# A graph layer's last product in groups of 512, 384 and 458 nodes, the middle one turned round

### Which function is being tuned?

```python
h = jnp.maximum(_layernorm(x, axis=-1), 0.0)

def adjacent_mat(adj):
    adj = adj + jnp.eye(adj.shape[0], dtype=adj.dtype)
    deg = jnp.sum(adj, axis=1)
    dinv = jnp.where(deg > 0, deg ** (-0.5), 0.0)
    return dinv[:, None] * adj * dinv[None, :]

y = adj @ (adjacent_mat((adj + adj.T) * 0.5) @ h)
return x + y
```

### What was edited?

The output becomes two tensors: `out_n`, the first 384 nodes upright (nodes x features), and `out_t`, the other 970 nodes turned round as before; the host joins them. Stage three has three `GROUPS`: 512 nodes turned round (nodes 384 to 895), 384 nodes upright (0 to 383), 458 nodes turned round (896 to 1353). In the upright group the weights are 128 columns of the piece and the moving operand is the row of z with all 512 features; it has UB = 3 banks instead of four. The sums (OUTPUTS, MADE) count 4, 3 and 4 results. The residual comes in two DMAs, `x_res` (turned round, 970 columns) and `x_res_n` (384 rows of x), and VectorE's wait counts both. PIECE is 512, so that a ring slot grows from 1408 to 1536 columns a part, and a tile `pad` of 64 bytes stands in front of the ring. Views of the ring for stage two are cut to the 1408 columns that they use. Only counts and names change in the other places.

```diff
-    D, N = out_t.shape
+    D, TURNED = out_t.shape
+    UPRIGHT = out_n.shape[0]
+    N = TURNED + UPRIGHT
...
-    PIECE = 468
+    PIECE = 512
     PER_SLOT = 3
-    SPANS = [(c0, min(PIECE, N - c0)) for c0 in range(0, N, PIECE)]
+    UB = UPRIGHT // P
+    GROUPS = ((True, UPRIGHT, PIECE), (False, 0, UPRIGHT), (True, UPRIGHT + PIECE, TURNED - PIECE))
+    OUTPUTS = [DB if turned else UB for turned, _, _ in GROUPS]
+    MADE = [sum(OUTPUTS[:k]) for k in range(len(GROUPS) + 1)]
...
-        x_res = at("x_res", [P, DB, N], f32, g_at)
-        y_out = at("y_out", [P, DB, N], f32, g_at + DB * N * 4)
+        x_res = at("x_res", [P, DB, TURNED], f32, g_at)
+        y_out = at("y_out", [P, DB, TURNED], f32, g_at + DB * TURNED * 4)
+        x_res_n = at("x_res_n", [P, UB, D], f32, g_at + 2 * DB * TURNED * 4)
+        y_out_n = at("y_out_n", [P, UB, D], f32, g_at + (2 * DB * TURNED + UB * D) * 4)
...
-        ring = sb("ring", [P, SLOTS, 2, NB * P], f32r)
+        sb("pad", [P, 16], f32)
+        ring = sb("ring", [P, SLOTS, 2, PER_SLOT * PIECE], f32r)
...
-        def out_bank(span, j):
-            return bank[4 * ((span + 1) % 2) + j][:, 0:SPANS[span][1]]
+        def out_bank(group, j):
+            turned, _, w = GROUPS[group]
+            return bank[4 * ((group + 1) % 2) + j][:, 0:w if turned else D]
...
             if k == FULL:
-                engine.wait_ge(out_ready, (span + 1) * DB)
+                engine.wait_ge(out_ready, MADE[group + 1])
...
             sp.dma_start(x_res[:, :, :], x_t.rearrange("(j p) n -> p j n", p=P)).then_inc(res_done, 16)
-            for c, (c0, w) in enumerate(SPANS):
-                for j in range(DB):
-                    sp.wait_ge(drained, NB + c * DB + j + 1)
-                    sp.dma_start(out_t[j * P:(j + 1) * P, c0:c0 + w], y_out[:, j, c0:c0 + w]).then_inc(out_done, 16)
-            sp.wait_ge(out_done, len(SPANS) * DB * 16)
+            sp.dma_start(x_res_n[:, :, :], x[0:UPRIGHT, :].rearrange("(b p) d -> p b d", p=P)).then_inc(res_done, 16)
+            for group, (turned, c0, w) in enumerate(GROUPS):
+                for j in range(OUTPUTS[group]):
+                    sp.wait_ge(drained, NB + MADE[group] + j + 1)
+                    if turned:
+                        t0 = c0 - UPRIGHT
+                        sp.dma_start(out_t[j * P:(j + 1) * P, t0:t0 + w],
+                                     y_out[:, j, t0:t0 + w]).then_inc(out_done, 16)
+                    else:
+                        sp.dma_start(out_n[j * P:(j + 1) * P, :], y_out_n[:, j, :]).then_inc(out_done, 16)
+            sp.wait_ge(out_done, MADE[-1] * 16)
...
-            def results(span):
-                c0, w = SPANS[span]
-                for j in range(DB):
-                    dve.wait_ge(out_ready, span * DB + j + 1)
-                    nc.vector.tensor_tensor(y_out[:, j, c0:c0 + w], out_bank(span, j), x_res[:, j, c0:c0 + w],
-                                            ALU.add).then_inc(drained, 1)
+            def results(group):
+                turned, c0, w = GROUPS[group]
+                for j in range(OUTPUTS[group]):
+                    dve.wait_ge(out_ready, MADE[group] + j + 1)
+                    if turned:
+                        t0 = c0 - UPRIGHT
+                        total, residual = y_out[:, j, t0:t0 + w], x_res[:, j, t0:t0 + w]
+                    else:
+                        total, residual = y_out_n[:, j, :], x_res_n[:, j, :]
+                    nc.vector.tensor_tensor(total, out_bank(group, j), residual, ALU.add).then_inc(drained, 1)
...
-            dve.wait_ge(res_done, 16)
+            dve.wait_ge(res_done, 32)
...
-                    last = nc.tensor.matmul(out_bank(span, j), z[0:r, k, parts[0], j * P:(j + 1) * P],
-                                            both[0:r, parts[1], 0:w], start=k == 0 and parts == (0, 0),
+                    if GROUPS[group][0]:
+                        stationary, moving = z[0:r, k, parts[0], j * P:(j + 1) * P], both[0:r, parts[1], 0:w]
+                    else:
+                        stationary, moving = both[0:r, parts[0], j * P:(j + 1) * P], z[0:r, k, parts[1], :]
+                    last = nc.tensor.matmul(out_bank(group, j), stationary, moving, start=k == 0 and parts == (0, 0),
                                             stop=k == FULL and parts == ways[-1])
...
-                    for j in range(DB):
-                        last = third(span, k, j)
+                    for j in range(OUTPUTS[group]):
+                        last = third(group, k, j)
```

More of the change, by code:

```diff
@@ L5, with graph_layer @@
 P = 128
-def graph_layer(nc: bass.Bass, x: bass.AP, A: bass.AP, AT_in: bass.AP, x_t: bass.AP, out_t: bass.AP):
+def graph_layer(nc: bass.Bass, x: bass.AP, A: bass.AP, AT_in: bass.AP, x_t: bass.AP, out_t: bass.AP, out_n: bass.AP):
     f32 = mybir.dt.float32
@@ L164, in graph_layer @@
         PIECES = PER_SLOT * SLOTS
-        NPIECES = len(SPANS) * NB
+        NPIECES = len(GROUPS) * NB
         def wait_slot(engine, c):
@@ L179, in piece @@
         def piece(q):
-            span, k = divmod(q, NB)
-            c0, w = SPANS[span]
+            group, k = divmod(q, NB)
+            _, c0, w = GROUPS[group]
             slot = (C_SECOND + q // PER_SLOT) % SLOTS
@@ L194, in wait_piece_free @@
                 return
-            span, k = divmod(q - PIECES, NB)
+            group, k = divmod(q - PIECES, NB)
             if k == FULL:
-                engine.wait_ge(out_ready, (span + 1) * DB)
+                engine.wait_ge(out_ready, MADE[group + 1])
             else:
-                engine.wait_ge(piece_used, span * FULL + k + 1)
+                engine.wait_ge(piece_used, group * FULL + k + 1)
         block = ctx.enter_context(nc.Block())
@@ L358, in head_column @@
                 wait_slot(act, c)
-                v = ring[:, c % SLOTS, 0, :].rearrange("p (k c) -> p k c", c=P)
+                v = ring[:, c % SLOTS, 0, 0:NB * P].rearrange("p (k c) -> p k c", c=P)
                 nc.scalar.copy(v[:, :, 0:cols], S_hi[:, 0:NB, c0:c0 + cols]).then_inc(heads, 1)
@@ L532, in rest_column @@
                 dve.wait_ge(heads, c + 1)
-                v = ring[:, c % SLOTS, :, :].rearrange("p t (k c) -> p t k c", c=P)
+                v = ring[:, c % SLOTS, :, 0:NB * P].rearrange("p t (k c) -> p t k c", c=P)
                 nc.vector.tensor_tensor(v[:, 1, 0:FULL, 0:cols], S_hi[:, 0:FULL, c0:c0 + cols],
@@ L608, in _ @@
                     rest_piece(q)
-            dve.wait_ge(res_done, 16)
+            dve.wait_ge(res_done, 32)
             for q in range(PIECES, NPIECES):
-                span, k = divmod(q - PIECES, NB)
+                group, k = divmod(q - PIECES, NB)
                 if k == FULL:
-                    results(span)
+                    results(group)
                 rest_piece(q)
-            results(len(SPANS) - 1)
+            results(len(GROUPS) - 1)
         @block.tensor
@@ L658, in second, with third @@
                 last.then_inc(chunk_used, 1)
-            def third(span, k, j):
-                _, _, w, both = piece(span * NB + k)
+            def third(group, k, j):
+                _, _, w, both = piece(group * NB + k)
                 ways = ((0, 0), (0, 1), (1, 0)) if k < FULL else ((0, 0), (1, 1))
@@ L680, in _ @@
             pe.wait_ge(drained, LO)
[L681 to L685, removed]
+            final = len(GROUPS) - 1
+            for group in range(len(GROUPS)):
+                for k in range(NB if group < final else K_SPLIT):
+                    pe.wait_ge(rests, C_THIRD + group * NB + k + 1)
+                    if group == 0 and k == LO:
                         pe.wait_ge(drained, LO + 1)
-                    if span == 0 and k == FULL - 1:
+                    if group == 0 and k == FULL - 1:
                         pe.wait_ge(drained, NB)
-                    if span == 0 and k == FULL:
+                    if group == 0 and k == FULL:
                         pe.wait_ge(tail_z_done, 32)
-                    if span > 1 and k == 0:
-                        pe.wait_ge(drained, NB + (span - 1) * DB)
-                    for j in range(DB):
-                        last = third(span, k, j)
+                    if group > 1 and k == 0:
+                        pe.wait_ge(drained, NB + MADE[group - 1])
+                    for j in range(OUTPUTS[group]):
+                        last = third(group, k, j)
                         if k == FULL:
@@ L699, in _ @@
             pe.wait_ge(rests, C_THIRD + NPIECES)
-            for j in range(DB):
+            for j in range(OUTPUTS[final]):
                 for k in range(K_SPLIT, NB):
@@ L715 @@
     full = n // P * P
+    upright = 3 * P
     tail = n - full
@@ L724 @@
     for name, a in (("x", blocks(x)), ("adj", blocks(adj)), ("adj_t", blocks(adj.T)),
-                    ("x_t", np.ascontiguousarray(x.T))):
+                    ("x_t", np.ascontiguousarray(x[upright:].T))):
         arrays[f"in_{name}_dram"] = a
```

(5 more changed lines are left out.)

### Where does the old version spend its time?

One profiled execution on the slowest core, in us unless ns is written; L12 is line 12 of the kernel. 1 busy time (PEld: TensorE's weight loads), 2 busy tenths in 40 slices (PEclk: granted clock), 3 DMA queues, 4 the chain that ended last, 5 costly groups with the idle time before them and its releaser, 6 DMA issues.

```text
span 172.9 us, 2107 instructions
## 1 busy us (share of the span) xinstructions
PE 168.1 (97%) x759; PEld 142.7 (83%) x759; DVE 89.5 (52%) x191; ACT 76.6 (44%) x144; POOL 29.5 (17%) x55
## 2 busy tenths in 40 slices
PE   6999999999999999999999999999999999999993
PEld 5678888878888888876788888888888889999992
DVE  1598888888998888934235052127321225400022
ACT  2847888888888747722506212212221122200000
POOL 5123455555444620000000000000000000000000
PEclk9999999999999999999999999999999999999999
DMA  5999999999991000000015910003200001400005
GB/s 165 405 404 405 405 411 409 414 407 401 395 239 35 0 0 2 0 0 4 0 35 170 425 46 4 0 0 134 88 0 4 0 0 39 183 0 4 0 3 195
DMA packets 8312, 25.20 MB, mean 146 GB/s; under 512 B 900, under 2 KB 2948, under 8 KB 8302
## 3 DMA queue, kind: packets, MB, share of 16 engines
q1 hardware_dynamic: 7869, 24.38, 37.7%
q10 hardware_dynamic: 432, 0.69, 1.1%
HBM read 22.14 MB, written 2.77 MB: 144 GB/s over the span
## 4 chain that ended last, share of the span: by engine, by line
PE 94%; DMA 3%; DVE 1%; SPq 0%; issue 0%; DVEq 0%
PE bank L621 47%; PE bank L665 45%; DMA AT<-in_adj_t_dram 3%; PE bank L673 1%; DVE S L423 0%; DVE y_out L561 0%; SPq L219 0%; SPq L209 0%; DVEq L422 0%
## 5 line engine op out<-in xcount | busy, mean ns | idle before, releaser
L621 PE MATMUL bank<-g,ring 128*128 128x512 f32 (+1 forms) x352 | 81.1, 392 | 0.1
L665 PE MATMUL bank<-ring,z 128*128 128x468 f32 (+2 forms) x384 | 78.7, 366 | 0.0
L621 PEld LDWEIGHTS bank<-g,ring 128*128 128x128 f32 (+1 forms) x352 | 64.6, 184 | 16.6 <-issue 0.8
L665 PEld LDWEIGHTS bank<-ring,z 128*128 128x128 f32 (+1 forms) x384 | 72.2, 188 | 6.5
L365 ACT CAST ring<-AT 128x468 fp32r<-128x468 f32 (+1 forms) x33 | 18.2, 569 | 43.6 <-PE bank L665 43.6
L543 DVE TENSOR_TENSOR ring<-AT,ring 128x468 fp32r<-128x468 f32 (+1 forms) x30 | 18.2, 626 | 34.2 <-ACT ring L365 27.9
L279 POOL TENSOR_TENSOR power<-base,neg_half 128x2 f32<-128x2 f32 (+1 forms) x11 | 13.8, 1259 | 11.2 <-DVE base L454 11.2
L561 DVE TENSOR_TENSOR y_out<-bank,x_res 128x468 f32<-128x468 f32 (+1 forms) x12 | 7.0, 623 | 16.8 <-PE bank L665 16.8
L370 ACT ACTIVATE z<-bank,d_scale 128x512 fp32r<-128x512 f32 (+1 forms) x12 | 7.4, 693 | 14.1 <-PE bank L621 14.1
L440 DVE SCALAR_TENSOR_TENSOR S<-S,AT 128x1024 f32<-128x1024 f32 (+1 forms) x11 | 13.4, 1216 | 0.1
L346 ACT CAST ring<-S 128x1024 fp32r<-128x1024 f32 x10 | 10.5, 1048 | 3.5 <-DVE S L440 3.4
(11 more groups left out here) (56 smaller groups left out, 53.0 us busy)
## 6 DMA issues: line engine op xcount, KB each, us to landing
S<-in_adj_dram SPq DMA_DIRECT2D x9, 677.0 KB, 8.2
AT<-in_adj_t_dram SPq DMA_DIRECT2D x9, 677.0 KB, 9.4
x_in<-in_x_dram SPq DMA_DIRECT2D x11, 256.0 KB, 6.7
x_res<-in_x_t_dram SPq DMA_DIRECT2D x1, 2708.0 KB, 9.4
out_dram<-y_out SPq DMA_DIRECT2D x8, 234.0 KB, 2.2
out_dram<-y_out SPq DMA_DIRECT2D x4, 209.0 KB, 1.9
S<-in_adj_dram ACTq DMA_DIRECT2D x2, 256.0 KB, 4.2
AT<-in_adj_t_dram SPq DMA_DIRECT2D x2, 256.0 KB, 4.8
```

The costliest lines, as they stand in the source:

```text
L621: return nc.tensor.matmul(dst, stationary, rhs[0:r, parts[1], :], start=first, stop=final)
L665: last = nc.tensor.matmul(out_bank(span, j), z[0:r, k, parts[0], j * P:(j + 1) * P], both[0:r, parts[1], 0:w], start=k == 0 and parts == ( ...
```

### How long did it take before?

| | |
|---|---|
| median of 3 runs | 175.09 us (174.61 to 175.38) |
| the profiled execution's own time | 174.73 us |
| its span, first to last instruction | 172.9 us |
| TensorE busy, share of the span | 168.1 us, 97% |
| VectorE / ScalarE / GpSimd busy | 89.5 / 76.6 / 29.5 us |
| stages one and two on the chain | 81.07 us, 352 matmuls |
| stage three on the chain | 78.54 us, 384 matmuls |
| HBM read / written | 22.14 / 2.77 MB |

### What was expected?

TensorE, busy 97% of the span, was taken as the bound. Stage three -0.65 us, last addition +0.03 and last store +0.10 sum to -0.52 us, giving 174.2 or 174.6; stated 174.4 us, range 173.2 to 175.8.

### What happened to the run time?

The kernel now needs 0.76% less time.

The changed kernel takes 173.68 us (median of 4 runs, 173.62 to 173.85), the kernel before beside it 175.08. The ratio is 0.9924, with an interval of 0.9901 to 0.9947: 1.3 us less, 0.8%. The forecast was 174.4, inside a range of 173.2 to 175.8. The sign was right, but the gain is about twice the 0.7 us of the stated figure and two and a half times the 0.52 us of its sum. The profiled execution took 173.72 us with a span of 171.9. Behind the title, "turned round" is said of the output that is features x nodes; the middle group is the upright one, turned only against what it was before.

The account below looks back on a forecast made before the run.

Parts of the forecast that it names:

- What bounds: Whole kernel: TensorE bounds it, busy 97% of the span; the distance between matmul starts and the end decide.
- Fewer matmuls: Stage three: 352 matmuls instead of 384 at the same columns; some 0.4 us saved as fixed cost of 32 matmuls.
- the line through two widths: Matmul distance fitted through 418 and 512 wide: 0.423 ns for each column plus a fixed 12.6 ns for each matmul.
- Rival C: Stage three: distance goes by columns, so fewer matmuls save nothing; 78.53 us as before, total 175.2 us; chance 0.08.
- The price of the new widths: Stage three: 224 matmuls at 229.4 ns, 128 at 206.5 ns; 77.88 us in all, -0.65 us.
- The ring 64 bytes further on: Line 621's 352 matmuls: the ring's shift taken as 0, with ends of 0.56 to 1.44 us either way.
- The ends from one trace: Ring's shift: spread among three 468-wide pieces, 1.6 to 4.1 ns a matmul, taken as bounds either way.
- Rival A: Line 621: the ring's new place also shortens its matmuls, -0.56 to -1.44 us; total 173.0 to 173.9 us; chance 0.28.
- A's sign: Stages one and two: line 621 off by over 0.5 us from 81.1 us.
- Pieces, residuals, sums, end: Stage three: making pieces, two residual loads and group sums cost 0 each; last addition +0.03 us, last store +0.10 us.

Follow-up runs that it names:

- both mended: The changed kernel with BY_KIND 6 instead of 5 and the 74-column block's columns 192 bytes on in their slot: 173.18 us, ratio 0.9912 against the kernel before.
- all 64 on: The changed kernel with another 64 bytes in front of all its tiles (z, g, AT and the ring): 173.76 us, ratio 0.9941 against the kernel before.

### Why was the prediction right, and where it was not?

**What bounds.** Right but for one point. Almost everything came from the distance of matmul starts and the 0.1 us at the end, but at step 5 of stage one VectorE held TensorE by some 0.2 us already in the kernel before, which its chain, all matmuls, did not show.

**Fewer matmuls.** The mechanism was right: the middle group turned round shows 0.4 us for the 32 matmuls, as worked out, with the fixed cost per matmul (13.8 ns against the 12.6 of the line through two widths). The exchange of the operands does not cloud this, since at this place of the ring both roles take 227.3 ns at 512 wide. Rival C is out. The Trainium skill's small gap (TensorE: Matmul & The Clock Gate, Back-to-back issue gap), which that section gives for a matmul by itself and not for a stream of loads and matmuls, makes 215.8 ns at 512 wide; the traces disagree, no group or block of stages two and three here came under 227.

**The price of the new widths.** Mis-sized in both directions. 224 matmuls at 512 wide took 227.3 ns, not 229.4: -0.47 us. 128 at 458 took 208.3, not 206.5: +0.23 us. Stage three by starts was 77.6 us against the 77.88 of the sum. Rightly reasoned was that pieces which all begin alike would all be equal; wrongly, that they would run at the old price of the 229.4 block. That price is the middle group's without the pad (229.3); the first group's is then 233.5.

**The ring 64 bytes further on.** This is the step that failed: "I take 0", because a load of 188 ns has time to spare. The place of the ring is no matter of load time: loads of 128 columns take 188 ns in the changed kernel and 188 to 189 with the pad of 32, where matmuls are 6 ns further apart. Without the pad the new groups cost 0.4% instead of gaining 0.8%. The ends from one trace, 1.6 to 4.1 ns a matmul, hold for line 642's 128-column matmuls, but not for the first group (6.2 ns) and the 74-column block (5.8 ns). Rival A had the mechanism: line 642's 128-column matmuls fell by 2.2 ns. Its sum did not come: A gave line 621 a gain of 0.56 to 1.44 us, and the line takes 80.91 us instead of 81.07, well under the 0.5 us that the prediction had named as A's sign. The gain was mostly lost for two reasons that the prediction didn't have. The 74-column block pays 5.8 ns more (+0.19 us), and VectorE holds step 5 at 38.0 us, where 0.26 us of the gain end. With both mended, line 621's 81.07 us became 80.25.

**Pieces, residuals, sums, end.** Right: cost 0, 0, 0 and +0.1 us.

**Luck.** One sign that the prediction named against its forecast came: a fall of over 1 us. The total fell by 1.3 us by the ratio, by 1.4 by the medians. That 173.68 still lies in the range, and within A's 173.0 to 173.9, is in part luck. Of the 1.4 us between the medians, 0.15 are line 621's, 0.95 stage three's, where the sum had 0.65, and 0.35 are the distance of one profiled execution from its median; +0.1 is the end.

**The rule behind the place.** Each value below is a distance between 512-wide matmuls with 128 weight columns. The ring stands 170,944 bytes plus the pad behind z, by the sizes of the tiles between (two zones of 45,056, AT 64,992, S_hi 15,840), z and g stand a multiple of 256 apart, and all columns used begin at multiples of 512 within their rows. What is listed is the weights' start less the moving operand's in bytes, modulo 256:

| difference | distance | seen where |
|---|---|---|
| 0 | 227.2 to 227.5 ns | the change, all 64 on, pad 320; ring as weights and as moving operand |
| 32 | 233.3 ns | pad 32, first group |
| 64 | 233.1, 233.5 ns | pad 128, ring as weights; no pad, first group |
| 192 | 229.3, 229.4 ns | before; no pad, ring as weights; pad 128, first group |
| 224 | 233.1, 233.2 ns | pad 32, ring as weights |

At 64 and at 192 two kernels agree with ring and z in exchanged roles, which is what a difference must do. That the difference decides, and that a shift of 256 changes nothing, the runs show; why these values come out they don't show, and 96, 128 and 160 were not tried. The order holds for this shape alone. With 74 weight columns it is another one (227.5 ns at 192, about 230 at 224, 233.4 at 0, 232.8 at 64), and at 458 wide too (206.8 at 32, 208.3 at 0, 208.9 at 192, 210.1 at 64).

### What carries over to other kernels?

Where TensorE streams without a gap, weigh the place of the two operands against each other as a cost of its own: here a tile of 64 bytes decided whether a regrouping was a gain or a loss. A profile for each of a few places tells which is better; one trace of one place did not. Make all pieces of a shape begin at the same phase, so that one pad serves all of them; other shapes may want another place, as the 74-column block and the 458-wide group did. When a stretch of the bounding engine gets faster, find the point in it where the next engine is only just in time or a little late; here the gain stopped there until that wait was moved as well.

### What did the runs show of the hardware that was not expected?

- The distance of 512-wide `float32r` matmuls with 128 weight columns depends on the two operands' relative start, by up to 6 ns in 227 (2.7%), as in the table above; a shift of 256 bytes changes nothing. The Trainium skill (SBUF — State Buffer, Specifications) names cachelines of 16 bytes; differences of 32 and 64 bytes, whole multiples of that, each cost 6 ns here.
- Weight loads of 188 ns don't keep matmuls from following each other every 173.8 ns; by these durations two loads are under way at once for some 14 ns.
